# A four-layer kernel: the first attention's front rearranged, and each expert's first tokens sought in two halves

### What does this kernel compute?

```python
    def _L0_attn_ref(x, wq, wk, wv, wo):
        import jax, jax.numpy as jnp
        import numpy as np
        D_MODEL = 128
        NUM_HEADS = 16
        D_K = 128
        D_V = 128
        D_IN = 128
        THETA = 10000.0
        B, S = (2, 256)

        def _rope(t, theta):
            hd = t.shape[-1]
            inv_freq = 1.0 / theta ** (jnp.arange(0, hd, 2, dtype=jnp.float32) / hd)
            pos = jnp.arange(t.shape[-2], dtype=jnp.float32)
            ang = pos[:, None] * inv_freq[None, :]
            cos, sin = (jnp.cos(ang), jnp.sin(ang))
            tp = t.reshape(t.shape[:-1] + (hd // 2, 2))
            t0, t1 = (tp[..., 0], tp[..., 1])
            out = jnp.stack([t0 * cos - t1 * sin, t0 * sin + t1 * cos], axis=-1)
            return out.reshape(t.shape)
        b, s, _ = x.shape
        hd = D_K // NUM_HEADS
        hdv = D_V // NUM_HEADS
        q = jnp.einsum('bsd,de->bse', x, wq).reshape(b, s, NUM_HEADS, hd).transpose(2, 0, 1, 3)
        k = jnp.einsum('bsd,de->bse', x, wk).reshape(b, s, NUM_HEADS, hd).transpose(2, 0, 1, 3)
        v = jnp.einsum('bsd,de->bse', x, wv).reshape(b, s, NUM_HEADS, hdv).transpose(2, 0, 1, 3)
        q = _rope(q, THETA)
        k = _rope(k, THETA)
        scale = 1.0 / jnp.sqrt(jnp.asarray(hd, jnp.float32))
        scores = jnp.einsum('hbqd,hbkd->hbqk', q, k) * scale
        causal = jnp.tril(jnp.ones((s, s), dtype=bool))
        scores = jnp.where(causal, scores, -jnp.inf)
        attn = jax.nn.softmax(scores, axis=-1)
        o = jnp.einsum('hbqk,hbkd->hbqd', attn, v)
        o = o.transpose(1, 2, 0, 3).reshape(b, s, D_V)
        return jnp.einsum('bsd,de->bse', o, wo)
...
    def _L3_ffn_ref(hidden_states, gate_w, w_gate, w_up, w_down):
        import jax, jax.numpy as jnp
        import numpy as np
        NUM_EXPERTS = 64
        TOP_K = 8
        HIDDEN = 128
        INTER = 96
        BATCH, SEQ = (1, 128)
        CAPACITY = 32

        def _moe_forward(hidden_states, gate_w, w_gate, w_up, w_down):
            B, S, H = hidden_states.shape
            x = hidden_states.reshape(-1, H)
            T = x.shape[0]
            logits = (x @ gate_w.T).astype(jnp.float32)
            probs = jax.nn.softmax(logits, axis=-1)
            topk_p, topk_i = jax.lax.top_k(probs, TOP_K)
            topk_p = topk_p / jnp.sum(topk_p, axis=-1, keepdims=True)
            flat_e = topk_i.reshape(-1)
            onehot = jax.nn.one_hot(flat_e, NUM_EXPERTS, dtype=jnp.int32)
            pos_all = jnp.cumsum(onehot, axis=0) - 1
            pos = jnp.take_along_axis(pos_all, flat_e[:, None], axis=1)[:, 0]
            x_rep = jnp.repeat(x, TOP_K, axis=0)
            dispatch = jnp.zeros((NUM_EXPERTS, CAPACITY, H), x.dtype)
            dispatch = dispatch.at[flat_e, pos].set(x_rep, mode='drop')
            g = jax.nn.silu(jnp.einsum('ech,eih->eci', dispatch, w_gate))
            u = jnp.einsum('ech,eih->eci', dispatch, w_up)
            y = jnp.einsum('eci,ehi->ech', g * u, w_down)
            valid = pos < CAPACITY
            y_tok = y[flat_e, jnp.minimum(pos, CAPACITY - 1)]
            w = (topk_p.reshape(-1) * valid.astype(topk_p.dtype)).astype(x.dtype)
            out = (y_tok * w[:, None]).reshape(T, TOP_K, H).sum(axis=1)
            return out.reshape(B, S, H)
        return _moe_forward(hidden_states, gate_w, w_gate, w_up, w_down)
...
    x = L0_attn_x
    x = x + _L0_attn_ref(_layernorm(x, axis=-1), wq, wk, wv, wo)
    x = x + _L0_ffn_ref(...)     # local attention and gated FFN, two layers
    x = x + _L1_attn_ref(...)    # attention with a look-ahead term
    x = x + _L1_ffn_ref(...)     # 8 experts, top 2
    x = x + _L2_attn_ref(...)    # recurrent mixing
    x = x + _L2_ffn_ref(...)     # experts choose tokens, attention among them
    x = x + _L3_attn_ref(...)    # state-space layer
    x = x + _L3_ffn_ref(_layernorm(x, axis=-1), gate_w, w_gate, w_up, w_down)
    return x
```

### What was edited?

At the front, the first block is gone. X comes in two loads (batch 0 first, the rest later), the constants in two; the first attention's weights have two semaphores; VectorE clears q_stack and rows 0 to 95 of k_stack ahead of the norm, and casts the masks after batch 0's parts are split. Each part's rows are written as soon as that part is there, and ScalarE issues the key reads of the first group. The late weights (L2a, L3a, L3g, two parts of L2f) are loaded after those of L0f, behind batch 0's reads. In the last layer the keys of batches 0 and 1 lie on partitions 0 to 63 and those of batches 2 and 3 on 64 to 127, 1024 columns each. The 32 highest are sought in both halves at once, two matmuls bring the two lists of 32 side by side, and the same search runs again over these 64. The reads of a group that SyncE issues are now ordered three for q, then three for k.

```diff
+        def read_keys(eng, b, g):
+            at = g % 2 * PER
+            for i in range(PARTS):
+                eng.dma_start(k_stack[32 * i:32 * i + BLOCK, at:at + PER, :],
+                              k_rows[b % 2, g * PER:(g + 1) * PER, :, :, :].rearrange(
+                                  "n j d s -> (j d) n s")).then_inc(stacked[g % 2], 16)
+
         with nc.Block() as block:
             @block.sync
             def _(sp):
-                load_weights(core, sp, ("L2a", "L3a", "L3g"))
-                load_parts(core, sp, "L2f", ("router", "angles"))
-                sp.wait_ge(setup, SETUP)
+                def load_own(stage, key):
+                    core.load(sp, stage, w[key], core.dram["L0a_" + key])
+
+                sp.dma_start(core.X[:, 0:TB, :], x_dram[:, 0:TB, :]).then_inc(core.first_x_loaded, 16)
+                sp.dma_start(core.cf[:, 0:C_ORDER8], core.dram["consts"][:, 0:C_ORDER8]).then_inc(core.const_loaded, 16)
+                load_own("L0a_first", "qk")
+                load_own("L0a_first", "cos")
+                load_own("L0a_first", "sin")
+                load_own("L0a_first", "v")
+                sp.dma_start(core.cf[:, C_ORDER8:CONST_COLS],
+                             core.dram["consts"][:, C_ORDER8:CONST_COLS]).then_inc(core.masks_loaded, 16)
+                load_own("L0a", "causal_t")
+                sp.dma_start(core.X[:, TB:NT, :], x_dram[:, TB:NT, :]).then_inc(core.x_loaded, 16)
+                load_own("L0a", "o")
+                sp.wait_ge(setup, STACKS)
+
+                def write_rows(half, j, i):
+                    if j == 1:
+                        sp.dma_start(k_rows[half, :, i, :, :], parts[:, half, 1, i, :]).then_inc(rows_written, 16)
+                        return
+                    for r in range(PARTS):
+                        sp.dma_start(q_rows[half, :, i, r, :, :], parts[:, half, 0, i, :]).then_inc(rows_written, 16)
+
                 for b in range(B):
                     half = b % 2
                     if b >= 2:
                         for parity in range(2):
                             sp.wait_ge(stacked[parity], (b - 1) * (G // 2) * 16 * READS)
-                    sp.wait_ge(q_parted, b + 1)
-                    for i in range(PARTS):
-                        for r in range(PARTS):
-                            sp.dma_start(q_rows[half, :, i, r, :, :], parts[:, half, 0, i, :]).then_inc(rows_written, 16)
-                    sp.wait_ge(k_parted, b + 1)
-                    for j in range(PARTS):
-                        sp.dma_start(k_rows[half, :, j, :, :], parts[:, half, 1, j, :]).then_inc(rows_written, 16)
+                    for j, parted in enumerate((q_parted, k_parted)):
+                        for i in range(PARTS - 1):
+                            sp.wait_ge(leading, b * 4 + j * 2 + i + 1)
+                            write_rows(half, j, i)
+                        sp.wait_ge(parted, b + 1)
+                        write_rows(half, j, PARTS - 1)
                     sp.wait_ge(rows_written, (b + 1) * 16 * WRITES)
                     for g in range(G):
                         number, at = b * G + g, g % 2 * PER
...
                             sp.dma_start(q_stack[32 * i:32 * i + BLOCK, at:at + PER, :],
                                          q_rows[half, g * PER:(g + 1) * PER, i, :, :, :].rearrange(
                                              "n r d s -> (r d) n s")).then_inc(stacked[g % 2], 16)
-                            sp.dma_start(k_stack[32 * i:32 * i + BLOCK, at:at + PER, :],
-                                         k_rows[half, g * PER:(g + 1) * PER, :, :, :].rearrange(
-                                             "n j d s -> (j d) n s")).then_inc(stacked[g % 2], 16)
+                        if number >= 1:
+                            read_keys(sp, b, g)
                     if b == 0:
-                        load_weights(core, sp, ("L0f",))
+                        load_weights(core, sp, ("L0f", "L2a", "L3a", "L3g"))
+                        load_parts(core, sp, "L2f", ("router", "angles"))
...
+                act.wait_ge(core.const_loaded, 16)
                 copy_tokens(0)
                 for j in range(2):
                     for i in range(2):
                         leading_part(0, j, i)
+                act.wait_ge(rows_written, 16 * WRITES)
+                read_keys(act, 0, 0)
                 act.wait_ge(values_laid, 3)
...
+                pe.wait_ge(core.const_loaded, 16)
                 for use in FIRST:
                     fill(0, use)
                     if use == "tokens":
-                        core.wait_weights(pe, "L0a")
+                        core.wait_weights(pe, "L0a_first")
                 pe.wait_ge(setup, SETUP)
...
-                ln.vector(dve, 0, tokens(0), normal)
                 c = Chain(dve, setup)
                 c(dve.memset(zero[:, :], 0.0))
                 c(dve.memset(q_stack[:, :, :], 0.0))
-                dve.memset(k_stack[0:ROWS, :, :], 0.0)
+                c(dve.memset(k_stack[0:ROWS, :, :], 0.0))
+                dve.wait_ge(core.first_x_loaded, 16)
+                ln.vector(dve, 0, tokens(0), normal)
                 c(dve.memset(k_stack[ROWS:P, :, :], 1.0))
-                core.wait_weights(dve, "L0a")
-                c(dve.tensor_copy(causal_t[:, :], w["causal_t"]))
-                assert c.n == SETUP
-                c.wait()
+                assert c.n == STACKS
+                core.wait_weights(dve, "L0a_first")
                 for j, kind in enumerate("qk"):
                     rotate(0, j, False)
                     rotate(0, j, True)
                 for j in range(2):
                     for i in range(2):
                         leave(0, j, i)
+                core.wait_weights(dve, "L0a")
+                c(dve.tensor_copy(causal_t[:, :], w["causal_t"]))
+                dve.wait_ge(core.masks_loaded, 16)
+                c(dve.tensor_copy(core.identb[:, :], core.ident))
+                c(dve.tensor_copy(core.causal[:, :], core.cf[:, C_CAUSAL:C_CAUSAL + P]))
+                c(dve.tensor_copy(core.window[:, :], core.cf[:, C_WINDOW:C_WINDOW + 2 * P]))
+                c(dve.tensor_copy(core.pair_mask[:, :], core.cf[:, C_PAIR:C_PAIR + P]))
+                dve.wait_ge(core.x_loaded, 16)
+                c(dve.memset(core.X[:, NT:NT + TB, :], 0.0))
+                assert c.n == SETUP
                 for n in range(SCORES):
...
-        keyT = sb("keyT", [E, T])
+        keyT = sb("keyT", [P, T // 2])
+        halves = sb("halves", [P, CAP])
+        both = sb("both", [E, 2 * CAP])
...
-        MARK = 8
+        HALF = 7
+        MARK = HALF + 1 + 2 * CAP // 8
...
-                        act.activation(keyT[:, b * S:(b + 1) * S], psK[0:E, :], ACT.Copy).then_inc(kt_ready, 1)
+                        rows = slice(b // 2 * E, (b // 2 + 1) * E)
+                        act.activation(keyT[rows, b % 2 * S:(b % 2 + 1) * S], psK[rows, :], ACT.Copy).then_inc(kt_ready, 1)
...
-                            last = pe.transpose(psK[0:E, t * P:(t + 1) * P], key[:, t, :], core.ident)
+                            last = pe.matmul(psK[b // 2 * E:(b // 2 + 1) * E, t * P:(t + 1) * P], key[:, t, :],
+                                             core.ident, start=True, stop=True)
                         last.then_inc(key_turned, 1)
 
+                    pe.wait_ge(mark, HALF)
+                    for j in range(2):
+                        last = pe.matmul(psL[0:E, j * CAP:(j + 1) * CAP], core.ident[:, j * E:(j + 1) * E], halves[:, :],
+                                         start=True, stop=True)
+                    last.then_inc(halves_joined, 1)
...
-                        c(dve.max(first[:, 8 * k:8 * k + 8], keyT[:, :]))
+                        c(dve.max(halves[:, 8 * k:8 * k + 8], keyT[:, :]))
+                        if k < CAP // 8 - 1:
+                            c.wait()
+                            c(dve.match_replace(keyT[:, :], halves[:, 8 * k:8 * k + 8], keyT[:, :], 0.0))
+                            c.wait()
+                    assert c.n == HALF, c.n
+                    dve.wait_ge(halves_joined, 1)
+                    c(dve.tensor_copy(both[:, :], psL[0:E, 0:2 * CAP]))
+                    c.wait()
+                    for k in range(CAP // 8):
+                        c(dve.max(first[:, 8 * k:8 * k + 8], both[:, :]))
                         c.wait()
                         if k < CAP // 8 - 1:
-                            c(dve.match_replace(keyT[:, :], first[:, 8 * k:8 * k + 8], keyT[:, :], 0.0))
+                            c(dve.match_replace(both[:, :], first[:, 8 * k:8 * k + 8], both[:, :], 0.0))
                             c.wait()
...
             place_weights(nc, earliest, core, ["L0a"])
-            with nc.Block() as block:
-                @block.sync
-                def _(sp):
-                    sp.dma_start(core.cf[:, :], dram["consts"]).then_inc(core.const_loaded, 16)
```

(62 more changed lines are left out.)

### Where does the old version spend its time?

How to read it: one execution, slowest core, us unless ns; L and a number is a source line. 1 busy time by engine, 2 the same in 40 slices (tenths; PEclk the granted TensorE clock), 3 DMA queues, 4 the chain that set the end, 5 groups by cost and what they waited for, 6 DMA issues and landing times. The chain is left out here.

```text
span 1803.4 us, 29535 instructions
## 1 busy us (share of the span) xinstructions
PE 1423.9 (79%) x10333; PEld 1000.7 (55%) x10333; DVE 1039.8 (58%) x3013; ACT 810.4 (45%) x1783; POOL 367.4 (20%) x554
## 2 busy tenths in 40 slices
PE   2778896898999888978999999987983436954297
PEld 1445453465666666746667676666971215832187
DVE  4656653788776777533545555553226965455643
ACT  1456664466556665525556556544641113311110
POOL 1222221543332324100000000042054410011130
PEclk8799998899999999989999999997996658975599
DMA  4142222100000000004000000022653000020110
GB/s 123 49 155 75 70 53 84 26 22 22 22 22 1 22 22 22 1 1 161 1 1 1 1 1 1 1 68 87 174 161 152 0 1 0 1 71 9 32 30 25
DMA packets 58158, 79.94 MB, mean 44 GB/s; under 512 B 8052, under 2 KB 46494, under 8 KB 56094
## 3 DMA queue, kind: packets, MB, share of 16 engines
q1 hardware_dynamic: 55198, 72.28, 13.7%
q0 software_dynamic: 2816, 5.77, 1.1%
HBM read 53.53 MB, written 17.04 MB: 39 GB/s over the span
## 5 line engine op out<-in xcount | busy, mean ns | idle before, releaser
L1589 DVE TENSOR_REDUCE L0a_neg_max<-L0a_psA 128x1 f32<-128x512 f32 (+3 forms) x256 | 109.2, 485 | 75.9 <-PE L0a_psA L1417 72.5
L1388 ACT ACTIVATE arena<-L0a_psB 128x512 f32<-128x512 f32 (+1 forms) x192 | 90.8, 524 | 56.3 <-PE L0a_psB L1442 56.2
L2434 PE MATMUL L0f_psR<-arena,L0f_hT 128*128 128x512 f32 x192 | 104.9, 646 | 14.1 <-ACT L0f_hT L2308 11.1
L2248 POOL TENSOR_TENSOR L0f_qk<-L0f_qk,L0f_part 128x512 f32<-128x512 f32 x64 | 81.0, 1266 | 151.7 <-DVE L0f_part L2516 151.7
L1790 ACT ACTIVATE L1a_probs<-L1a_psS,L1a_neg_max 128x512 f32<-128x512 f32 (+3 forms) x128 | 67.2, 528 | 71.2 <-DVE L1a_neg_max L2019 71.2
L1414 PE MATMUL L0a_psA<-L0a_k_stack,L0a_q_stack 96*128 96x512 bf16 (+3 forms) x256 | 68.2, 318 | 31.6 <-DMA L0a_k_stack<-L0a_k_rows 21.5
L2505 DVE TENSOR_REDUCE L0f_norms<-L0f_squares 128x8 f32<-128x512 f32 x64 | 43.7, 683 | 76.6 <-ACT L0f_squares L2313 76.5
L1885 PE MATMUL L1a_psS<-L1a_xT,L1a_proj 128*128 128x512 f32 (+3 forms) x256 | 85.0, 454 | 0.0
L1438 PE MATMUL L0a_psB<-L0a_q_stack,L0a_k_stack 99*128 99x512 bf16 (+3 forms) x256 | 66.7, 313 | 18.0 <-ACT L0a_q_stack L1380 17.8
L2255 POOL TENSOR_TENSOR L0f_qk<-L0f_qk,L0f_inv_norm 128x512 f32<-128x512 f32 x64 | 65.3, 1042 | 71.1 <-DVE L0f_inv_norm L2538 71.1
L1910 PE MATMUL L1a_psO<-L1a_probsT,L1a_proj 128*128 128x512 f32 (+3 forms) x256 | 78.0, 449 | 0.9 <-ACT L1a_probsT L1797 0.9
(11 more groups left out here) (534 smaller groups left out, 3747.2 us busy)
## 6 DMA issues: line engine op xcount, KB each, us to landing
arena<-in_L1f_up SPq DMA_DIRECT2D x46, 258.0 KB, 2.6
arena<-in_L3f_gate_up SPq DMA_DIRECT2D x4, 1536.0 KB, 12.4
L0a_q_rows<-L0a_parts SPq DMA_DIRECT2D x36, 128.0 KB, 2.4
L0a_q_stack<-L0a_q_rows SPq DMA_DIRECT2D x48, 96.0 KB
L0a_k_stack<-L0a_k_rows SPq DMA_DIRECT2D x48, 96.0 KB
L0f_v_over<-L0f_v SPq DMA_DIRECT2D x8, 520.0 KB, 5.8
L0f_v_over<-L0f_v SPq DMA_DIRECT2D x8, 390.0 KB, 3.8
arena<-in_L1a_qkv SPq DMA_DIRECT2D x1, 3072.0 KB, 10.4
```

Source lines behind the costliest of these rows:

```text
L1388: act.activation(probs[:, n % PSLOTS, unit_at[u]:unit_at[u] + unit_width_t(u)], psB[:, u, 0:unit_width_t(u)], ACT.Exp).then_inc(probs_read ...
L1589: last = dve.tensor_reduce(neg_max[:, n % 2, i:i + 1], psA[:, m % 2, at:at + (i + 1) * P], AX, ALU.max, negate=True)
L2248: pool.tensor_tensor(at, at, part[:, n % 2, :], ALU.add).then_inc(added_swapped, 1)
L2434: last = pe.matmul(ps, hT[:, t * P:(t + 1) * P], w["wqkv"][:, l, "qkv".index(kind), :], start=True, stop=True)
```

### How fast was the old version?

| what | value |
|---|---|
| median of three runs | 1801.6 us (1801.11 to 1803.38) |
| profiled execution | 1805.18 us, its span 1803.4 us, granted clock 0.886 |
| busy share: PE, DVE, ACT, POOL | 79%, 58%, 45%, 20% |
| X loaded, first DVE instruction that waited for it | 10.01 us |
| clears of q_stack and of k_stack's rows 0 to 95 | 1.76 us each |
| clear of k_stack's rows 96 to 127 | 3.47 us |
| last write of k rows issued; first read of the stacks issued | 43.33 us; 45.13 us |
| L0f loads issued, eight of them | 89.58 to 94.26 us |
| DMA in the stretch from 90 to 110 us | 297 GB/s, busy share 0.85 |
| last keys ready, keys' first MAX8 | 1689.1 us, 1689.21 us |
| MATCH_REPLACE8 over 64 x 2048 | 2267 ns each, three of them |
| first gather issued (POOL) | 1708.22 us |

### What was predicted before the run?

Two serial stretches were taken to bound the kernel where the change acts: the front before the first scores and the last layer's search. 1801.6 - 17 (front) + 3 (batch 1) - 5 (search) = 1782.6; predicted 1783 us, range 1776 to 1790.

### Did it help?

Run time went down by 0.99%.

The changed kernel took 1784.76 us (1784.09 to 1785.82) beside 1802.12 us (1801.11 to 1803.38) before: a ratio of 0.9901, interval 0.988 to 0.9922, or 17.4 us less. Its profiled execution took 1785.2 us, with a span of 1783.4; the one of before (1805.18) was 3 us above its median, so the two spans, 20.0 us apart, overstate the gain.

What follows compares the result with a forecast made beforehand.

Steps and rivals of the forecast that it cites:

- The norm and the clears: Front: two clears under the loads and a quarter of X starting the norm bring the first rotation 13 us earlier.
- The last clear: Front, between the norm's finish and the first rotation: 3.5 us with its gaps.
- Rows by parts: Front: q and k row writes start five microseconds earlier, then wait for parts; their last issue moves by another 2.7.
- Key reads on ScalarE's queue: Front: three of the first group's six reads go to ScalarE's queue, 1.2 us less.
- What batch 1 gives back: Batch 1: thirteen more loads ahead of its q rows cost 2.5 us by bandwidth, 5.6 by issues; 3 taken.
- The prediction's way to a slower kernel: Late weights delay batch 1's rows, PE idles and loses clock, start clears hinder each other: about 1805 us; slower 0.02.
- The search: Last layer, between last keys and gather: seven half-width steps, join and seven small ones, 11.5 us for 16.4, so -5.
- The join: Last layer's search, between the half-width steps and the seven small ones: about 0.65 us.

Runs made afterwards that it cites:

- the front alone: The changed kernel with the last layer's whole function, and so its search, put back to the old one (one 64 x 2048 tile): 1784.41 us, ratio to before 0.9891.
- the search alone: The kernel before with only the last layer's function replaced by the new one, its search in two halves: 1799.77 us, ratio to before 0.9979.

### Why was the prediction right, and where its steps missed?

The prediction was 1783 us, with 1776 to 1790; measured were 1784.8. The direction and the main cause held: the main cause of the 17.4 us is the new front of the first attention. With the front alone the kernel took 1784.41 us beside 1802.48, with the new search alone 1799.77; in the trace the first scores come at 34.80 us for 50.19. Several of its steps missed, and the sum came out near only because layers that were not touched ran faster, for which the forecast had no term: that part of the hit is luck. A lead, below, is how much sooner than in the kernel before a point is reached; the first maxima are VectorE's first row maxima over a batch's scores.

**The norm and the clears: right.** The forecast had the norm start at about 5.5 us and the first rotation at 14.5, 13 us earlier. The trace has 5.09 and 14.48 (before: 11.71 and 27.53). Two of its parts were measured: with X in one load behind the constants the rotation came at 19.44 us, 5.0 later; with the two clears back behind the norm at 16.99, 2.5 later. In that last kernel X was there at 3.66, so the clears ahead of the norm hold it up by 1.4 us and spare the rotation 4.1 behind it. No run put the first block and its barrier back alone. The traces show two things with them gone: with X landing at the same 10.0 us, the norm started 1.7 us sooner (9.99 for 11.71), and VectorE waited 1.24 us for the root from GpSimd in place of 3.18, since GpSimd's own clears, which before ran from 11.67 on and ahead of the root, now begin at 0.74. VectorE's clears and GpSimd's run at the same time now and don't hinder each other: 1.76 us each on VectorE as before, 1.80 each on GpSimd. The last clear, 3.47 us, still runs ahead of the rotation, but PE's q projection ends only 0.4 us after that clear, so it costs nearly nothing more. The Trainium skill, "VectorE: DVE Perf Modes", section "Zero memsets can be issued as uint32 (trn2)", says that a memset takes a cycle per element whatever the type. The trace agrees: 2048 elements of uint32 take 1.76 us, 4096 of bf16 3.47.

**Rows by parts: right in kind, undersized.** Forecast 2.7 us beyond the rotation's lead; the last row write was issued 15.80 us after the first rotation before and 12.39 after, so 3.4.

**Key reads on ScalarE's queue: wrong.** The forecast took 1.2 us off, since half of the first group's six reads are issued by a second engine. The issues did get shorter: all six were out 1.35 us after the first one began instead of 2.43. But the first scores came 6.2 us after the first read instead of 5.1, so 1.1 us were lost. The step failed because it took the time to issue the reads for the time until their data is there. Why the data took longer stays open. One candidate is that SyncE now puts the second group's three q reads out at once, so that more transfers share the DMA engines while the first group is awaited. With all reads back on one queue, q and k in turn, the first scores came at 33.62 us, with two queues at 34.80, but 0.6 of these 1.2 us were there before the first read; and from first read to scores the five profiles with two queues took 5.6 to 6.2 us, this one 5.6, and the old front 5.1 and 5.7. The ranges overlap, so this candidate is not shown, and part of the 1.1 us may be chance in the profile before. The Trainium skill, "DMA: Bandwidth & Descriptors", section "Issuing engines are not separate DMA queues", says that issues of several engines run on the same 16 DMA engines and save only the sequencer's time. The trace fits: the six issues took 1.1 us less, and the scores came no sooner for it.

**What batch 1 gives back: right in mechanism, its size varies around the forecast and above it.** Forecast 3 us; the lead fell from 15.4 us at the first maxima to 10.4 at batch 1's. In the kernel with the front alone, whose first layers are the same, it fell to 12.8, so the size goes from 2.6 to 5.0. The thirteen late loads took SyncE 9.5 us to issue (79.14 to 88.61), not 13 x 0.43 = 5.6, since single issues behind the queue's backlog took up to 1.5 us. With these loads moved behind the last batch's reads the lead at that point was 17.3 us, 4.5 to 6.9 more than with them, and the kernel took 1779.91 us. The prediction's way to a slower kernel, 25 us given back here, did not come about; of its signs only a weak one is there, a granted clock of 0.82 from the first maxima to batch 1's, where it was 0.85 before.

**The search: its own cost right, its price missed.** Forecast 11.5 us for 16.4; measured 11.9. The join took 0.7 and 0.2 us where 0.65 was taken. What the forecast left out is the turn of the keys: it cost nothing in the sum, but the plain matmul takes two rows of PE where the transpose took one, 1.97 us for 1.06 in a batch. In the kernel with the search alone that put the last batch 1.8 us later and its keys 0.9 more, so of 4.5 us only 1.8 arrived at the first gather; in the changed kernel 2.7 did, against 5 in the forecast. The 0.9 between the two is clock: the same eight matmul rows of the last batch's router took 1.97 us in the kernel with the search alone and 1.10 in the changed one, where the granted clock from the third batch's keys to the last one's was 0.70 for 0.50 elsewhere in this part. In the times the search doesn't show on top of the front: 1784.76 us with it, 1784.41 without.

**What the sum doesn't explain.** The local parts of the changed kernel's profile add up to 15.4 - 5.0 + 2.7 = 13.1 us, and 17.4 were measured. The miss of about 4 us in the parts was made good in layers whose code is the same; in the profiles they ran 6.6 us shorter between batch 1's first maxima and the last layer's first norm. The stretches below are three in which PE is busy most of the time, and their time goes with the granted clock: the first part of the local attention layers, their rest, and the stage of layer 1's experts; columns: busy us and count of PE, PEld, DVE, ACT, POOL, then granted clock, DMA share, GB/s. Before:

```profile
306.43:416.51 110.08, 90.89 (x668) 55.48 (x668) 83.65 (x228) 58.86 (x100) 45.29 (x42) 0.87 0.20 59
416.51:786.22 369.71, 330.67 (x2867) 230.36 (x2867) 260.84 (x659) 214.64 (x340) 113.93 (x102) 0.95 0.06 14
...
1236.13:1344.10 107.97, 104.16 (x830) 100.44 (x829) 30.89 (x119) 61.92 (x228) 25.97 (x27) 0.93 0.56 162
```

The changed kernel:

```profile
297.75:406.09 108.34, 90.05 (x668) 55.39 (x668) 83.42 (x228) 58.99 (x100) 45.27 (x42) 0.88 0.20 60
406.09:771.50 365.41, 326.39 (x2867) 226.38 (x2867) 260.67 (x659) 214.32 (x340) 113.94 (x102) 0.97 0.06 14
...
1219.52:1325.10 105.58, 99.90 (x830) 95.68 (x829) 30.22 (x119) 61.74 (x228) 25.82 (x27) 0.97 0.58 165
```

The front alone, the same code in these layers again:

```profile
293.63:400.04 106.41, 86.56 (x668) 53.47 (x668) 83.51 (x228) 58.73 (x100) 45.28 (x42) 0.92 0.20 61
400.04:768.30 368.26, 329.24 (x2867) 229.75 (x2867) 260.70 (x659) 214.54 (x340) 113.93 (x102) 0.96 0.06 14
...
1216.30:1322.55 106.25, 99.88 (x830) 95.75 (x829) 31.28 (x122) 61.64 (x228) 26.61 (x28) 0.97 0.58 165
```

In the first stretch the work and counts are the same, but it took 110.1, 108.3 and 106.4 us at a granted clock of 0.87, 0.88 and 0.92. Single executions differ by several us even with the same code: from batch 1's first maxima to the last layer's first norm the changed kernel took 1524.4 us and the front alone 1520.7. And 15 timed executions of the kernel before ranged over 16 us. So chance could make up the excess. Two things speak against chance alone: the two profiles with the old front took 1531.04 and 1531.07 us for these layers, and all six with a new front were 4 to 10 us shorter; and in the kernel with the front alone the gain was 18.1 us by the median of four executions, more than the front's lead of 12.8 at batch 1's first maxima. Whether the new start has a lasting effect on the clock stays open; no run moved the start alone.

### What carries over to other kernels?

At a kernel's start, follow the first use of each load: loading a quarter of the input first was worth 5.0 us at the first rotation here, and clears that need none of it, put under the loads, 2.5; with the first block and its barrier gone as well it was 13. Loads merely moved later in a queue come back as a wait when the next batch's transfers stand behind them. Price what makes a shorter step possible (here a transpose that became a two-pass matmul, in each of four batches) as well as the step. A second issuing queue shortens the issues (by 1.1 us here); check in the trace whether the data lands sooner, as here it did not.

### What did the runs show of the hardware?

- MAX8 and MATCH_REPLACE8 cost by columns, not partitions: 64 x 2048 took 2286 and 2267 ns, 128 x 1024 took 1228 and 1208, 64 x 64 took 219 and about 200.
- A turn of 128 x 64 fp32 keys against the identity took one row of 421 ns as a transpose and two rows of 428 ns in the mean as a matmul. The Trainium skill, "TensorE: Matmul & The Clock Gate", section "Terms", calls the transpose mode four times faster for fp32; here four keys' tiles took 1.06 and 1.97 us, a factor of 1.9.
- Issues of small loads behind a backlog of 4 MB took SyncE up to 1.52 us each in the changed kernel, against 0.43 for most others; at its start one issue behind the first loads took 3.16.
- The same 668 matmuls of one unchanged stretch took 110.1, 108.3 and 106.4 us in three kernels, at a granted clock of 0.87, 0.88 and 0.92. From batch 1's first maxima to the last layer's first norm two kernels with the same code there differed by 3.7 us. The timed executions ranged over 1.7 us (changed kernel, 4 of them), 4.9 (front alone, 4) and 16 (before, 15).
